# Another order of work in a windowed-attention strip, with the first masked keys read from PSUM and two copies moved to VectorE

### Which function is being tuned?

```python
def _swin_block(x, p, shift, rpi, amask):
    h = _layernorm(x, p['n1g'], p['n1b']).reshape(B, H, W, C)
    if shift > 0:
        h = jnp.roll(h, (-shift, -shift), axis=(1, 2))
    xw = _window_partition(h)
    qkv = (xw @ p['qkv_w'].T + p['qkv_b']).reshape(B_, N, 3, NH, HD).transpose(2, 0, 3, 1, 4)
    attn = jnp.einsum('bhnd,bhmd->bhnm', q * SCALE, k)
    attn = attn + p['rpb'][rpi].transpose(2, 0, 1)[None]
    ...
    attn = jax.nn.softmax(attn, axis=-1)
    o = jnp.einsum('bhnm,bhmd->bhnd', attn, v).transpose(0, 2, 1, 3).reshape(B_, N, C)
    o = o @ p['proj_w'].T + p['proj_b']
    ...
    x = shortcut + h.reshape(B, H * W, C)
    y = _layernorm(x, p['n2g'], p['n2b'])
    y = jax.nn.gelu(y @ p['w1'].T + p['b1'], approximate=False)
    return x + y @ p['w2'].T + p['b2']
```

### What does the change do?

On TensorE, the value projection of a strip moves from the end of the strip before to behind the first scores of the strip itself. The scores of step 1 move into step 0, ahead of its second transposes and its variance matmul. On ScalarE, the first exponential comes ahead of the value copies, and the two copies of step 2 from `T` to `pt` go over to VectorE. On VectorE, addition and maximum of step 1 come ahead of the second normalisation, and the first masked keys of the next strip are computed from PSUM, bias added, in two operations and ahead of the residual addition; before, one operation made them from the keys in SBUF.

```diff
@@ TensorE
-            def values(g):
+            def values():
...
+                def attention_scores(k):
+                    if not exists(t, r):
+                        return
+                    if k == 0:
+                        pe.wait_ge(q_kept, g + 1)
+                    if not isinstance(n, int) or n + k > 0:
+                        pe.wait_ge(biased, n + k)
+                    pe.wait_ge(kbd_ready, n + k + 1)
...
                 for k in range(STEPS):
                     lagged = exists(t, r + (k - AV_LAG) // STEPS)
...
+                    if k != 1:
+                        attention_scores(k)
+                    if k == 0 and exists(t, r):
+                        pe.wait_ge(k_kept, g + 1)
+                        values()
                     if lagged:
                         transposes(n, k, 0)
                     early(layer, t, r, k)
+                    if k == 0:
+                        attention_scores(1)
                     if lagged:
                         transposes(n, k, 1)
                     late(layer, t, r, k)
-                    if k == 3 and exists(t, r + 1):
-                        pe.wait_ge(k_kept, g + 2)
...
-                    if k == 3 and exists(t, r + 1):
-                        values(g)
@@ ScalarE
                 exp(0)
+                if exists(t, r):
+                    keep_values(r, g)
                 keep(0, 0)
...
-                keep(2, 0)
                 if back:
                     gelu(1)
-                keep(2, 1)
-                if back:
                     act.preload_act_table_set(LN_EXP)
                 exp(2)
...
                 keep(3, 1)
-                if front:
-                    act.wait_ge(v_done, g + 2)
...
+            def keep_values(r, g):
+                act.wait_ge(v_done, g + 1)
...
@@ VectorE
+                    heads = hm4[:].unsqueeze(1).unsqueeze(3).broadcast_to([128, 2, 4, WT])
+                    if k == STEPS:
+                        dve.wait_ge(k_kept, g + 2)
+                        for i in (0, 1):
+                            last = V.scalar_tensor_tensor(kbd[0][:, i], F[1][:, i * WT:(i + 1) * WT].unsqueeze(1).broadcast_to([128, 4, WT]),
+                                                          vf[:, layer, 1:2], hm4[:].unsqueeze(2).broadcast_to([128, 4, WT]),
+                                                          ALU.add, ALU.mult)
+                        last.then_inc(kbd_ready, 1)
+                        return
...
+                def keep(k, i):
+                    m = n + k - AV_LAG
+                    if exists(t, r + (k - AV_LAG) // STEPS):
+                        dve.wait_ge(transposed, 2 * m + i + 1)
+                        if i == 0 and (not isinstance(m, int) or m > 1):
+                            dve.wait_ge(attended, m - 1)
+                        V.tensor_copy(pt[(k - AV_LAG) % 2][i][:].rearrange("p j (a c) -> p (j a) c", a=2)[:, :, 0:WT],
+                                      T[:].rearrange("p (x c) -> p x c", c=64)[:, :, 0:WT]).then_inc(pt_kept, 1)
...
+                add(1)
+                peak(1)
                 if back:
                     dve.wait_ge(rstd_ready["2"], g - 1)
...
-                add(1)
...
-                peak(1)
                 if exists(t, r):
                     blockdiag(2)
                 total(1)
                 add(2)
                 peak(2)
+                keep(2, 0)
                 if exists(t, r):
                     blockdiag(3)
+                keep(2, 1)
                 total(2)
...
                 total(3)
+                if front:
+                    blockdiag(4)
                 if exists(t, r - 1):
                     dve.wait_ge(projected, g)
...
-                if front:
-                    blockdiag(4)
```

More of the change, by code:

```diff
@@ L337, in body @@
                 n = g * STEPS
+                def attention_scores(k):
[7 more added lines that the diff above has]
+                    for i in (0, 1):
+                        for c in (0, 1):
+                            for a in (0, 1):
+                                p = slice(64 * a + 32 * c, 64 * a + 32 * c + 32)
+                                last = mm(P[half[a], c, i * 4 * WT:(i + 1) * 4 * WT], q[r % 2][p, 2 * k + i, :],
+                                          kbd[k % 2][p, i].rearrange("p h k -> p (h k)"), start=True, stop=True)
+                    last.then_inc(scores, 1)
                 for k in range(STEPS):
                     lagged = exists(t, r + (k - AV_LAG) // STEPS)
[L340 to L352, removed]
+                    if k != 1:
[3 more added lines that the diff above has]
+                        values()
                     if lagged:
@@ L464, in body @@
                 keep(3, 1)
-                if front:
-                    act.wait_ge(v_done, g + 2)
[L467 to L471, removed]
+            def keep_values(r, g):
+                act.wait_ge(v_done, g + 1)
+                for e in (0, 1):
+                    p = slice(64 * e, 64 * e + 64)
+                    last = A(vz[r % 2][p].rearrange("p a w (j s) -> p a (w j) s", s=48)[:, :, :, HD * e:HD * e + HD],
+                             FR[p, :, 0:256].rearrange("p a (x d) -> p a x d", d=HD), ACT.Copy)
+                last.then_inc(v_kept, 1)
             strips(act, body)
@@ L541, in blockdiag @@
                 def blockdiag(k):
[L543 to L549, removed]
+                    heads = hm4[:].unsqueeze(1).unsqueeze(3).broadcast_to([128, 2, 4, WT])
+                    if k == STEPS:
+                        dve.wait_ge(k_kept, g + 2)
+                        for i in (0, 1):
+                            last = V.scalar_tensor_tensor(kbd[0][:, i], F[1][:, i * WT:(i + 1) * WT].unsqueeze(1).broadcast_to([128, 4, WT]),
[3 more added lines that the diff above has]
+                        return
+                    V.tensor_tensor(kbd[k % 2][:],
+                                    ks[r % 2][:, 2 * k * WT:2 * (k + 1) * WT].rearrange("p (i t) -> p i t", t=WT)
+                                    .unsqueeze(2).broadcast_to([128, 2, 4, WT]), heads, ALU.mult).then_inc(kbd_ready, 1)
+                def keep(k, i):
[6 more added lines that the diff above has]
+                                      T[:].rearrange("p (x c) -> p x c", c=64)[:, :, 0:WT]).then_inc(pt_kept, 1)
                 def add(k):
@@ L571, in total @@
                     j, i = n + k - EXP_LAG, (k - EXP_LAG) % R
-                    if exists(t, r + (k - EXP_LAG) // STEPS):
+                    there = exists(t, r + (k - EXP_LAG) // STEPS)
+                    if there:
                         dve.wait_ge(exps, j + 1)
```

### What did one profiled run look like?

How to read it: one execution, slowest core, us unless ns; L and a number is a source line. 1 busy time by engine, 2 the same in 40 slices (tenths; PEclk the granted TensorE clock), 3 DMA queues, 4 the chain that set the end, 5 groups by cost and what they waited for, 6 DMA issues and landing times.

```text
span 8623.3 us, 307873 instructions
## 1 busy us (share of the span) xinstructions
PE 7287.9 (85%) x109729; PEld 4576.7 (53%) x109729; DVE 6231.3 (72%) x30668; ACT 5139.2 (60%) x15592; POOL 2741.9 (32%) x3800
## 2 busy tenths in 40 slices
PE   7888888788888844677777777777999999999998
PEld 4555555455555521455554555545666666666665
DVE  6777777677777755666666666666888888888886
ACT  6777777677777754444444444444666666666664
POOL 4555555455555500000000000001444444444443
PEclk9999999899999966555555555555888888888887
DMA  0000000000000034100000000000111111111110
GB/s 22 12 12 12 12 12 12 16 19 20 21 19 21 19 96 135 31 11 11 11 11 10 11 10 11 11 11 19 30 29 30 30 30 30 30 30 30 29 29 25
DMA packets 610241, 208.48 MB, mean 24 GB/s; under 512 B 426976, under 2 KB 609424, under 8 KB 609696
## 3 DMA queue, kind: packets, MB, share of 16 engines
q1 hardware_dynamic: 609824, 202.09, 9.4%
HBM read 98.30 MB, written 103.55 MB: 23 GB/s over the span
## 4 chain that ended last, share of the span: by engine, by line
PE 46%; DVE 7%; ACT 4%; issue 2%; DMA 0%; POOL 0%; SPq 0%; DVEq 0%; POOLq 0%; ACTq 0%
PE g_G L1075 33%; DVE g_N L1384 5%; PE m_U L1145 5%; ACT g_rz L1253 4%; PE m_Y L1145 4%; PE m_A L1145 4%; DVE g_zh L1390 2%; PE m_B L1182 0%; PE m_B L1214 0%; DVE m_hm L1488 0%; DVE g_zh L1393 0%; DVE g_zh L1391 0%; ACT m_hg L1316 0%; PE m_B L1145 0%; DMA g_ident<-consts 0%
## 5 line engine op out<-in xcount | busy, mean ns | idle before, releaser
L1075 PE MATMUL g_G<-g_zh,g_wz 128*128 128x16 f16 (+1 forms) x28503 | 1607.9, 180 | 630.7 <-DVE g_zh L1390 613.2
L1075 PEld LDWEIGHTS g_G<-g_zh,g_wz 128*128 128x128 f16 x28503 | 1220.5, 104 | 1456.6 <-DVE g_zh L1390 1269.8
L1253 ACT ACTIVATE g_rz<-g_G 128x32 f32<-128x32 f32 x3168 | 634.0, 200 | 2263.8 <-PE g_G L1075 2261.3
L1075 PE MATMUL g_G<-g_zn,g_wh 128*128 128x16 f16 (+1 forms) x28503 | 1587.4, 178 | 0.0
L1384 DVE TENSOR_TENSOR_SCAN g_N<-g_rz,g_G 128x32 f32<-128x32 f32 x3168 | 724.8, 229 | 1069.0 <-ACT g_rz L1253 985.2
L1075 PEld LDWEIGHTS g_G<-g_zn,g_wh 128*128 128x128 f16 x28503 | 1174.9, 102 | 167.6
L484 POOL TENSOR_TENSOR s<-s,mx 128x784 f32<-128x784 f32 x512 | 866.5, 1692 | 945.2 <-DVE mx L568 916.6
L1255 ACT ACTIVATE g_omz<-g_rz,g_half_s 128x16 f32<-128x16 f32 x3168 | 974.8, 308 | 102.9
L1558 POOL TENSOR_TENSOR m_dif<-m_fw,m_rv 128x256 f32<-128x256 f32 x99 | 72.1, 728 | 3030.2 <-DVE g_h L1401 3030.2
L491 POOL TENSOR_TENSOR pn<-ex,rc 128x784 f32<-128x784 f32 x512 | 771.8, 1507 | 468.2 <-DVE rc L576 468.2
L1075 PE MATMUL g_G<-g_x,g_wi 128*128 128x128 f16 x3564 | 817.3, 301 | 0.0
(11 more groups left out here) (234 smaller groups left out, 13483.6 us busy)
## 6 DMA issues: line engine op xcount, KB each, us to landing
hist<-g_h SPq DMA_DIRECT2D x396, 64.0 KB, 2.0
m_res<-resid SPq DMA_DIRECT2D x198, 64.0 KB, 1.9
m_rv<-hist SPq DMA_DIRECT2D x396, 32.0 KB, 2.1
m_fw<-hist SPq DMA_DIRECT2D x396, 32.0 KB, 2.0
out<-m_y SPq DMA_DIRECT2D x198, 64.0 KB, 1.6
tok<-xo SPq DMA_DIRECT2D x64, 196.0 KB, 2.0
b_x<-tok SPq DMA_DIRECT2D x56, 224.0 KB, 3.1
resid<-b_res SPq DMA_DIRECT2D x56, 224.0 KB, 2.0
```

The lines of the kernel that those rows point to most:

```text
L1075: return nc.tensor.matmul(dst, a, b, start=start, stop=True, skip_group_check=True)
L1253: A(rz[:, :, :, 1], RZ[u][:, :, j, :], ACT.Tanh, scale=0.5 * unscale).then_inc(rz_ready, 1)
```

### How fast was the old version?

| | |
|---|---|
| time, median of 3 runs | 8626.75 us (8620.35 to 8627.91) |
| time of the profiled execution | 8625.18 us, span 8623.3 us |
| busy shares of the span | PE 85%, DVE 72%, ACT 60%, GpSimd 32% |
| 100 to 1500 us (layer 0), of 1400 us | PE 1250.44, DVE 1068.04, ACT 1107.92, GpSimd 748.38 us busy; granted clock 1.00 |
| 1650 to 3050 us (layer 1), of 1400 us | PE 1218.60, DVE 1070.12, ACT 1080.30, GpSimd 792.28 us busy; granted clock 1.00 |
| value copies of two strips of layer 0 that follow each other | start at 802.67 and 826.48 us |
| value copies of a strip of layer 1 | start at 2414.29 us |
| a pair of VectorE operations that read PSUM (L621, 371 elements and fewer) | 0.74 us |

### What did the forecast say?

ScalarE was taken to pace the ring, from value copies to second table load. Layer 0: -0.86 - 0.75 + 0.95 + 0.5, about -0.15 us a strip; layer 1 -0.1 to -0.2; some 20 us over 128 strips: 8605 us, 8545 to 8650.

### Did it help?

About level: a run takes 0.34% less time than it did.

The changed kernel takes 8599.83 us (8592.98 to 8601.7, nine runs), against 8626.75 us before in the same comparison. The ratio is 0.9966, with a 95% interval of 0.9956 to 0.9977: 26.9 us faster. The profiled execution has a span of 8599.2 us, 24.1 us less than before.

The account below looks back on a forecast made before the run.

Parts of the forecast that it names:

- the second of the two step 2 copies: On ScalarE, between second GELU pair and table load: without this copy the load follows the pair directly, returning 0.75 us.
- The first copy: On ScalarE in step 2: it bought only time in which the up matmuls ran anyway, so moving it returns nothing.
- The keys: First masked keys on VectorE: 0.65 us for two halves from PSUM; still taking 1.73 us would delay value copies 1.5 us more.
- Value copies later: On ScalarE: scores now stand ahead of values, so the value copies start about 0.95 us later in a strip.
- The step that failed: Value copies to first logarithm: early exponential -0.86 us, step 1 scores +0.5 us in layer 0, about +0.55 in layer 1.
- the exponential moved away: On ScalarE: the first exponential now runs in the 1.79 us wait for the value matmuls, worth 0.86 us.
- the step 1 scores in the way: TensorE, step 0: scores ahead of second transposes and variance matmul cost 0.5 us in layer 0, about 0.55 in layer 1.
- The way to the slower side: Late step 2 copy on VectorE holds TensorE before down matmuls; fourth scores miss addition by 0.4 us a strip: 8660 us; slower 0.18.
- Barely in time: VectorE has room for both copies, but its second maximum ends late, leaving the last scores barely in time.

### Why was the prediction right, and where a step of it missed?

**The time.** Forecast were 8605 us and a gain of some 20 us; the change took 8599.83 us against 8626.75 us, a gain of 26.9 us. The attention stage is a ring of waits between the engines, one turn a strip. A turn lost 0.18 us (23.82 to 23.64) in layer 0 and 0.22 us (22.45 to 22.23) in layer 1, where about 0.15 and 0.1 to 0.2 us had been forecast.

**The main cause.** What made the kernel faster is the second of the two step 2 copies leaving ScalarE. It stood between the second GELU pair and the table load, and that stretch fell from 1.82 to 1.08 us. With both copies back on ScalarE the kernel took 8678.33 us, 78.5 us more than the changed kernel and 51.6 us more than the kernel before; with only the first one back it took 8588.57 us, so the loss is the second copy's. The early place of the first masked keys is needed too: with the keys still made from PSUM but at the old place the kernel took 8663.26 us, also more than before. The gain is only 26.9 us because most of it is given back: with the step 1 scores, their addition and maximum at their old places the kernel took 8525.76 us, so these three moves together cost 74.1 us.

**The first copy is worth nothing.** The forecast said so, since the up matmuls run in that time anyway. With that copy alone back on ScalarE the turns stayed at 23.64 and 22.22 us, against 23.64 and 22.23.

**The keys.** The forecast said that two operations of together 0.65 us from PSUM replace one of 1.73 us, which VectorE had made beside GpSimd's product of the probabilities; they took 0.66 us. It missed that the place was enough. Made from SBUF at the new place, ahead of GpSimd's product, the keys took 0.50 us and the kernel 8579.91 us, 20 us less than with the PSUM form. Made from PSUM at the old place, during GpSimd's product, they took 0.74 us and the kernel 8663.26 us. So either remedy ends the wait behind GpSimd, and with the PSUM form the early place is worth 66.3 us on top. The Trainium skill, page "SBUF — State Buffer", section "Who interferes with whom", says that a VectorE instruction with two SBUF inputs contends with a GpSimd instruction that reads SBUF, one with at most one SBUF input outside the 2-port modes doesn't, and issue order decides who blocks. These traces agree: the SBUF form took 1.73 us when it started 0.19 us into the product and 0.50 us when it started ahead of it, with GpSimd's product at 1.60 instead of 1.50 us. The PSUM form has one tensor from SBUF, the head mask, and inside the product it took 0.74 us, 0.08 us more than ahead of it.

**Value copies later.** 0.95 us was forecast for putting the scores ahead of the values, and the stretch from the last copy of the old strip to the value copies grew by 1.00 us.

**The step that failed** is the split of one stretch into two independent terms. The stretch runs on ScalarE from the value copies to the first logarithm (of the second normalisation), and the terms were the exponential moved away, -0.86 us, and the step 1 scores in the way, +0.5 us in layer 0 and +0.55 us in layer 1. The net was near (4.77 to 4.33 us, -0.44 against -0.36 in layer 0), the parts were not. The scores cost 0.82 us in layer 0 and 0.51 us in layer 1. With them at their old place the stretch is 3.51 us, 1.26 us below before: 0.88 us from the start of the exponential to the next instruction, and 0.38 us of shorter waits for TensorE's matmuls. These waits shrank because in layer 0 TensorE reaches the matmul that embeds the next strip 1.34 us after the value copies begin, where it took 2.57 us before, with the first scores in between. So the move that delays the value copies by 1.00 us gives time back here, and the forecast has no term for that; this is read from the traces, as the move was not taken back alone. With the step 1 scores early, TensorE's list sets the stretch in layer 0, and the early exponential earns nothing there: with it put back behind the value copies, layer 0 turned in 23.63 us, as it does with the exponential early, layer 1 in 22.59 instead of 22.23 us, and the kernel took 8620.69 us, 23.7 us more and not the 110 us that 0.86 us in each of 128 strips would make. The forecast counted along one engine's list where two engines run close to each other; two errors of opposite sign met, so that the net came near is in part luck.

**The way to the slower side** didn't happen. It had the late copy on VectorE hold up TensorE until the fourth scores miss their addition. In a layer 0 strip the copies end at 819.90 us, the fourth scores at 821.44 us and their addition starts at 821.78 us, so 0.34 us is left, where it was 1.15 us before. "Barely in time" was right.

**What stays open.** The move of the values behind the first scores wasn't undone alone, so its net worth is not measured. In the traces the start of the last value product of the old strip and the start of the values lie 0.48 us apart before and 1.52 us after; 0.82 us of the difference is the first scores, which stand between them now, and 0.15 us a wait for the masked keys.

### What carries over to other kernels?

In a ring of waits, cut one turn at landmarks of the engine that sets the pace and compare the pieces; an instruction taken from a piece counts only up to the wait of the next engine in line, so credits and debits within one piece are not added but tested. An operation that another engine blocks can be freed by its place as well as by its operands; try the place first: here it was enough, and 20 us better than new operands at the same place. When a change bundles several moves, take each one back: here the two copies on VectorE were worth 78 us, and the early step 1 scores with their addition and maximum cost 74 us.

### What did the runs show of the hardware that was not expected?

- The masked keys made from SBUF were held up when GpSimd's operation had started first (1.73 us), and hardly when they started first (0.50 us). After the change the fourth masked keys of a strip fell into the same trap at a new point: behind the copy to `pt` they start 0.31 us after GpSimd's subtraction and take 1.62 us where most of their kind take 0.56 us. The second copy to `pt`, whose transposes end at 818.67 us, starts only behind them, at 819.35 us.

```profile
817.50 1.50 POOL L491 TENSOR_TENSOR s<-s,mx 128x784 f32<-128x784 f32 x1 [1.51 <-DVE mx L590]
817.81 1.62 DVE L560 TENSOR_TENSOR kbd<-ks,hm 128x392 f32<-128x392 f32 x1
```

- From the last `f_xn` to the end of the span, nearly all of it stages that no edit touches, the eight profiles show 5592.9 to 5606.1 us. A difference of some 10 us between two kernels is therefore better read from the turns and not from the time alone.
- The table load took 1.28 us each time. The Trainium skill, page "ScalarE: Activation LUTs", section "What ACT_TABLE_LOAD costs", gives about 1283 ns for it, which agrees; it adds about 1380 ns of drain for a switch, and here the load starts 0.01 us after the GELU pair ends and the exponential 0.01 us after the load (818.42 plus 1.28, and 819.71 us), so the whole way from GELU to exponential took 1.30 us and no such gap shows in this trace; the measurement decides here.
